# Attention product with v's high and low parts side by side, in a fused attention and LoRA kernel

### What does this kernel compute?

```python
# x: (64, 32, 512) float32
x = x + attn(cond_mix(x, cond))     # per-sample 32x32 channel mix, then attention: 32 query heads, one shared k and v
x = x + ffn(conv(x, cond) + fside)  # 9-tap grouped conv, then W_org plus 8 LoRA experts, mixed per sample

# inside attn, per sample (32 positions, head dimension 16):
q = (h @ Wq).reshape(b, s, 32, 16)
k, v = split(h @ Wkv)               # 16 columns each, shared by all heads
attn = softmax(q @ k.T / 4 + alibi, causal)
out = einsum('bhqk,bkd->bqhd', attn, v).reshape(b, s, 512) @ Wo
```

### Which lines change?

`vdiag` now holds v's high part in its first 64 columns and its low part in the other 64. Two matmuls per product, with the high and the low part of the probabilities, leave two partial sums on partitions 0 to 63 and 64 to 127 of the result. ScalarE copies the lower partial sum to `osum` in SBUF, in two pieces; VectorE adds the other to it; then ScalarE and VectorE split `osum` on 128 partitions at once.

```diff
-        vdiag = sb("vdiag", [P, 2, GB, 2, 4, HD], F32R)
+        vdiag = sb("vdiag", [P, GB, 2, 4, HD], F32R)
+        osum = sb("osum", [P, NQ, DIM])
...
             def attend(b, q):
...
-                    mm = split_mm(avbank[q][:, m // 2, m % 2 * GT:(m % 2 + 1) * GT],
-                                  vs[HI], vs[LO], ps[HI], ps[LO], True, True)
+                    out = avbank[q][:, m // 2, m % 2 * GT:(m % 2 + 1) * GT]
+                    pe.matmul(out, both, ps[HI], start=True, stop=False)
+                    mm = pe.matmul(out, both, ps[LO], start=False, stop=True)
                 mm.then_inc(av_mm, 1)
...
             def out_proj(b, q):
-                pe.wait_ge(o_hi, 2 * (NQ * b + q + 1))
-                pe.wait_ge(o_lo, 2 * (NQ * b + q + 1))
+                pe.wait_ge(o_hi, NQ * b + q + 1)
+                pe.wait_ge(o_lo, NQ * b + q + 1)
...
-            def o_split(b, q):
+            def o_copies(b, q):
                 act.wait_ge(av_mm, NQ * b + q + 1)
                 for half in range(2):
-                    copy(o_part(b, HI, half, q), av_part(half, q)).then_inc(o_hi, 1)
+                    copy(osum_part(half, q), av_part(LO, half, q)).then_inc(o_copy, 1)
+
+            def o_split(b, q):
+                act.wait_ge(o_add, 2 * (NQ * b + q + 1))
+                copy(o_part(b, HI, q), osum_view(q)).then_inc(o_hi, 1)
...
             def front_and_back(g):          # ScalarE
                 b = g - 1
+                o_copies(b, 0)
                 o_split(b, 0)
+                o_copies(b, 1)
                 o_split(b, 1)
                 c1_split(g)
...
-            pool.memset(vdiag[:].bitcast(F32).rearrange("p s b z c d -> p (s b z c d)"), 0.0).then_inc(zeroed, 1)
...
+            def o_total(b, q):
+                for half in range(2):
+                    dve.wait_ge(o_copy, 2 * (NQ * b + q) + half + 1)
+                    dve.tensor_tensor(osum_part(half, q), av_part(HI, half, q), osum_part(half, q), add)\
+                       .then_inc(o_add, 1)
+
             def o_rest(b, q):
-                dve.wait_ge(o_hi, 2 * (NQ * b + q + 1))
-                for half in range(2):
-                    dve.tensor_tensor(o_part(b, LO, half, q), av_part(half, q),
-                                      o_part(b, HI, half, q).bitcast(F32), sub).then_inc(o_lo, 1)
+                dve.wait_ge(o_hi, NQ * b + q + 1)
+                dve.tensor_tensor(o_part(b, LO, q), osum_view(q), o_part(b, HI, q).bitcast(F32), sub)\
+                   .then_inc(o_lo, 1)
...
             def front_and_back(g):          # VectorE
                 b = g - 1
+                o_total(b, 0)
                 o_rest(b, 0)
                 c1_bias(g, False)
+                o_total(b, 1)
                 o_rest(b, 1)
                 attn_residual(b, 0)
```

More of the change, by code:

```diff
@@ L121, in q_half, with av_part @@
             return q_x[:, s, :].rearrange("p (b c s) -> p b c s", b=GB, c=PH)[:, :, 2 * k:2 * k + 2, :]
-        def av_part(half, q):
-            return avbank[q][0:64].rearrange("p a (b h s) -> p h s (a b)", b=2, h=HC)[:, 4 * half:4 * half + 4]
+        def av_part(part, half, q):
+            return avbank[q][64 * part:64 * part + 64].rearrange("p a (b h s) -> p h s (a b)", b=2,
+                                                                 h=HC)[:, 4 * half:4 * half + 4]
         def is_last(b):
@@ L144, in attn_row, with o_part, osum_part, osum_view @@
             return sc[q] if is_last(b) else row[q]
-        def o_part(b, s, half, q):
-            return o_of(b)[64 * half:64 * half + 64, s, :, q * P:(q + 1) * P].rearrange("p h (s b) -> p h s b", b=4)
+        def o_part(b, s, q):
+            return o_of(b)[:, s, :, q * P:(q + 1) * P]
+        def osum_part(half, q):
+            return osum[64 * half:64 * half + 64, q, :].rearrange("p (h s b) -> p h s b", h=4, b=4)
+        def osum_view(q):
+            return osum[:, q, :].rearrange("p (h n) -> p h n", h=4)
         def yt_view(q):
@@ L201, in build @@
             sem("s_rec"), sem("s_norm"), sem("s_tr"), sem("p_hi"), sem("p_lo01"), sem("p_lo23"))
-        av_mm, o_hi, o_lo = sem("av_mm"), sem("o_hi"), sem("o_lo")
+        av_mm, o_copy, o_add, o_hi, o_lo = sem("av_mm"), sem("o_copy"), sem("o_add"), sem("o_hi"), sem("o_lo")
         wo_mm, x1_add = sem("wo_mm"), sem("x1_add")
@@ L316, in _ @@
                 load_weight(n)
-            sp.wait_ge(zeroed, 3)
+            sp.wait_ge(zeroed, 2)
             for h in range(HC):
@@ L453, in attend @@
                     n = 4 * q + m
-                    vs = [vdiag[:, s, n].rearrange("p z c d -> p (z c d)") for s in (HI, LO)]
+                    both = vdiag[:, n].rearrange("p s c d -> p (s c d)")
                     ps = [probsT[:, s, n].rearrange("p a b -> p (a b)") for s in (HI, LO)]
-                    mm = split_mm(avbank[q][:, m // 2, m % 2 * GT:(m % 2 + 1) * GT],
-                                  vs[HI], vs[LO], ps[HI], ps[LO], True, True)
+                    out = avbank[q][:, m // 2, m % 2 * GT:(m % 2 + 1) * GT]
+                    pe.matmul(out, both, ps[HI], start=True, stop=False)
+                    mm = pe.matmul(out, both, ps[LO], start=False, stop=True)
                 mm.then_inc(av_mm, 1)
@@ L547, in _ @@
                 agg_part(c)
-            pe.wait_ge(zeroed, 3)
+            pe.wait_ge(zeroed, 2)
             pe.wait_ge(agg_done, 4)
@@ L843, in v_spread @@
             def v_spread(g):
-                pool.wait_ge(zeroed, 3)
                 pool.wait_ge(v_tr, g + 1)
[L847 to L852, removed]
+                vs = vnat.rearrange("p (s b e) -> p s b e", s=2, e=2 * HD)
+                for s in (HI, LO):
+                    last = pool.tensor_tensor(
+                        vdiag[:, :, s], vs[:, s, :, HD:2 * HD].unsqueeze(2).to_broadcast((P, GB, 4, HD)),
+                        kp("quad").unsqueeze(1).unsqueeze(3).to_broadcast((P, GB, 4, HD)), ALU.mult)
+                last.then_inc(v_ready, 1)
             def heads(ap):
```

### What did one profiled run look like?

The page is one execution under the profiler, slowest core; times in us unless marked ns, Lnnn a source line. Parts: engine busy times, 40 slices in busy tenths (PEclk is TensorE's granted clock), DMA queues, the critical chain, the costliest instruction groups (busy, mean ns, idle before and its releaser), DMA issues.

```text
span 419.0 us, 6661 instructions
## 1 busy us (share of the span) xinstructions
PE 381.1 (91%) x2298; PEld 334.8 (80%) x2298; DVE 295.5 (71%) x506; ACT 144.4 (34%) x263; POOL 184.3 (44%) x156
## 2 busy tenths in 40 slices
PE   2759956999999999999999999999999999979996
PEld 1557845988898888987898889888899789877685
DVE  1895776579846976598658984697659864995343
ACT  3624632234423332423332442333243233233300
POOL 6573795129341762159213933186216821440000
PEclk9968988999999999999999999999999999989999
DMA  8333301310232004300231023201430034000301
GB/s 278 122 125 106 122 29 36 109 56 1 102 107 70 2 37 123 115 0 25 100 100 50 0 100 110 66 0 53 122 100 0 25 102 127 24 2 25 125 2 50
DMA packets 23934, 29.82 MB, mean 71 GB/s; under 512 B 2544, under 2 KB 12784, under 8 KB 23920
## 3 DMA queue, kind: packets, MB, share of 16 engines
q1 hardware_dynamic: 23360, 28.31, 20.8%
q10 hardware_dynamic: 560, 1.32, 0.9%
HBM read 19.13 MB, written 8.39 MB: 66 GB/s over the span
## 4 chain that ended last, share of the span: by engine, by line
PE 52%; DVE 29%; issue 8%; ACT 5%; DMA 3%; POOL 2%; DVEq 0%; ACTq 0%; SPq 0%
PE rows L351 7%; PE rows L353 6%; PE rows L352 6%; PE feat L353 6%; PE feat L351 6%; PE feat L352 6%; DVE soft L1066 4%; DVE ssum L1076 3%; DVE smx L1071 3%; PE aux L351 3%; DVE soft L1089 3%; PE aux L353 3%; PE aux L352 3%; ACT o_h L608 2%; DMA keep<-in_keep 2%
## 5 line engine op out<-in xcount | busy, mean ns | idle before, releaser
L860 POOL TENSOR_TENSOR soft<-soft,smx 128x512 f32<-128x512 f32 x32 | 34.1, 1066 | 85.6 <-DVE smx L1071 84.7
L871 POOL TENSOR_TENSOR soft<-soft,srec 128x512 f32<-128x512 f32 x32 | 36.2, 1134 | 2.1 <-DVE srec L1078 2.1
L351 PE MATMUL feat<-c_y,wd 128*128 128x256 f32 x128 | 36.7, 287 | 0.0
L351 PE MATMUL feat<-c_y,wq 128*128 128x256 f32 x128 | 36.5, 285 | 0.0
L353 PE MATMUL feat<-c_y,wq 128*128 128x256 f32 x128 | 36.3, 284 | 0.0
L352 PE MATMUL feat<-c_y,wq 128*128 128x256 f32 x128 | 36.3, 283 | 0.0
L642 ACT ACTIVATE soft<-soft 128x512 f32<-128x512 f32 x32 | 20.1, 628 | 46.8 <-POOL soft L860 46.8
L352 PE MATMUL feat<-c_y,wd 128*128 128x256 f32 x128 | 36.2, 282 | 0.0
L353 PE MATMUL feat<-c_y,wd 128*128 128x256 f32 x128 | 36.0, 281 | 0.0
L801 POOL TENSOR_TENSOR c_y<-tmp,c_y 128x512 fp32r<-128x512 f32 x14 | 17.7, 1289 | 41.2 <-ACT c_y L608 41.2
L847 POOL TENSOR_TENSOR vdiag<-tmp,keep 128x1024 fp32r<-128x1024 f32 x8 | 16.0, 2005 | 44.7 <-DVE tmp L1040 44.7
(11 more groups left out here) (204 smaller groups left out, 1212.3 us busy)
## 6 DMA issues: line engine op xcount, KB each, us to landing
xin<-swap SPq DMA_DIRECT2D x16, 256.0 KB, 2.7
xin<-in_x SPq DMA_DIRECT2D x7, 512.0 KB, 3.2
x<-in_x SPq DMA_DIRECT2D x14, 256.0 KB, 2.4
swap<-x SPq DMA_DIRECT2D x14, 256.0 KB, 2.3
out<-x SPq DMA_DIRECT2D x14, 256.0 KB, 2.0
kdiag<-soft SPq DMA_DIRECT2D x64, 32.0 KB, 2.0
staging<-in_wq SPq DMA_DIRECT2D x3, 256.0 KB, 8.0
staging<-in_wo SPq DMA_DIRECT2D x3, 256.0 KB, 2.4
```

What stands on the lines that cost most here:

```text
L351: pe.matmul(out, a_hi, b_hi, start=first, stop=False)
L860: pool.tensor_tensor(s, s, smx[:, p, :].unsqueeze(2).to_broadcast((P, 2 * HC, SEQ)), ALU.subtract).then_inc(s_sub, 1)
L871: pool.tensor_tensor(s, s, srec[:, p, :].unsqueeze(2).to_broadcast((P, 2 * HC, SEQ)), ALU.mult).then_inc(s_norm, 1)
```

### How fast was the old version?

| | before |
|---|---|
| median of 3 runs | 420.67 us (419.7 to 420.75) |
| profiled execution, its own time | 420.83 us |
| its span | 419.0 us |
| TensorE matmul busy | 381.1 us (91%) |
| VectorE busy | 295.5 us (71%) |
| GpSimd busy | 184.3 us (44%) |
| ScalarE busy | 144.4 us (34%) |
| chain that ended last | TensorE 52%, VectorE 29%, issue 8%, ScalarE 5% |

### What happened to the run time?

The edit cost 3.9% of the run time.

The changed kernel took 436.82 us (median; 436.11 to 437.77) against 420.71 us for the kernel before on the same chip: ratio 1.0392, 95% interval 1.0358 to 1.0425, 16.1 us slower.

What follows compares the result with a forecast made beforehand. TensorE was taken to idle before the output projection, waiting for the serial ScalarE and VectorE chain: seven groups at 2.1 us, about 15 us, plus about 0.5 us in the last, gave 436 us, range 430 to 442.

Steps and rivals of the forecast that it cites:

- What the shorter product saves is lost in waits: Attention products on TensorE: first product's saving lost waiting for probabilities; second's, at most 0.6 us, before the output projection.
- First projection 1.0 us late: First half's output projection: copies, adds, split and subtract in series move its start from 158.53 to 159.5, 1.0 us late.
- Second projection 2.1 us late: Second half's output projection: c1 bias adds, two adds, split and subtract move its start from 161.42 to 163.55.
- Seven groups at 2.1 us, 15 us: Loop groups: each loses the second projection's 2.1 us because everything later hangs on it, about 15 us over seven.
- The last group, 0.5 us: Last group, which has no overlap: the longer chain adds about 0.5 us.
- The clearing of vdiag is off the path: Removed clearing of the vdiag buffer: claimed not to be on the path; no size given.
- The other side: Rival: probabilities come early, TensorE's shorter products set the pace, two times 0.6 us over eight groups, about 411 us; faster 0.05.

### Why was the prediction right, and which term it lacked?

**The main cause.** The kernel became 16.1 us slower because the output projection waits for a longer chain between ScalarE and VectorE: copies and adds of the two partial sums now stand ahead of the split into high and low parts. With the copies and adds left out and the two-stream product kept, the kernel took 421.29 us against 420.78 us before, no difference. With everything kept, TensorE sat idle 16.9 us ahead of the projection's first matmuls, against 4.1 us before.

**What the shorter product saves is lost in waits: right.** The prediction said so for both halves. In the changed kernel TensorE waits 0.48 us ahead of the second product and 1.53 us ahead of the projection. Four matmuls per half put back into the product (a third stream) took those waits down to nothing and 1.05 us, and the two projections kept their distances from the product (2.73 and 6.62 us, against 2.71 and 6.60 us).

**First projection 1.0 us late: right (0.9 us).** It was worked out from the copies, the adds, one split and one subtract in series, and the distance from the product's start went from 1.80 to 2.71 us. The costs on 128 partitions were taken from those on 64, and the trace of the changed kernel bears it out. Its instructions on the tile osum (duration ns minimum/median/maximum, first and last start):

```profile
L618 ACT ACTIVATE osum<-score x16: 592/593/594, 59.1 to 390.7; 64x512 f32<-64x512 f32 x16
L1117 DVE TENSOR_TENSOR osum<-score,osum x16: 673/683/685, 63.9 to 392.0; 64x512 f32<-64x512 f32 x16
...
L618 ACT ACTIVATE o_h<-osum x14: 629/630/632, 65.3 to 354.4; 128x512 fp32r<-128x512 f32 x14
L1122 DVE TENSOR_TENSOR o_h<-osum,o_h x14: 691/692/693, 66.0 to 355.1; 128x512 fp32r<-128x512 f32 x14
```

Twice the partitions, read from SBUF instead of PSUM, cost 6% more on ScalarE and 1% more on VectorE, so one split on 128 partitions in place of two on 64 about halves that work. Partitions and source changed together, so the rows do not part the two. The Trainium skill (VectorE: DVE Perf Modes, "Why `tensor_reduce` can't reduce along partition axis") says that each of the 128 partition lanes is an independent pipeline. By that rule the number of partitions would not enter VectorE's time, and VectorE's rows agree (683 against 692 ns). Yet nothing of it reached the end, since the sum costs two copies and two adds on 64 partitions first.

**Second projection 2.1 us late: right (1.9 us), and for the reason given.** The prediction had VectorE's c1 bias adds (the bias of the channel mix for the next group's front) stand ahead of the second half's adds, and the distance from the product's start went from 4.69 to 6.60 us. With the adds moved ahead of them, and a third stream that left TensorE's clock up in every loop group after the first, the kernel took 428.46 us (ratio to before 1.0192), against 434.74 us (1.0336) with the third stream alone: this order is some 6 us of the 16. Another 8.3 us remain in that kernel; by its rows most of them are the chain of the first half, which the other order left as it was (some 0.9 us in each of six loop groups). The last 2 us go with TensorE's clock (below).

**Seven groups at 2.1 us, 15 us: right in sum, in part by luck.** From the first product of the first group to that of the last the profiled executions took 331.7 us instead of 316.5 us, 15.2 us more. But some 2 us of that are TensorE's clock, for which the prediction had no term. With the third stream in the product, where every one of these groups had the granted clock that it had before, the same seven groups took 329.65 us, 13.2 us more: 1.4 us in the first, 2.0 us in each of five, 1.7 us in the seventh. So the chain was charged slightly too much, and the clock filled the gap.

**The last group, 0.5 us: right for the chain, without the clock.** From its first product to its FFN base product (its first W_org matmul) it took 25.4 us instead of 23.7 us, 1.7 us more. The first 12 us of that last group in the kernel before, in the one with the third stream, in the changed kernel, in the one with the copies and adds left out, and in the one with both the other order and the third stream (stretch, us, TensorE busy, granted clock, DMA share, GB/s; one fence for each):

```profile
374.63:386.63 12.00, 11.17 (x52) 0.86 0.07 22
```

```profile
388.52:400.52 12.00, 11.03 (x50) 0.86 0.04 14
```

```profile
388.74:400.74 12.00, 9.74 (x38) 0.72 0.03 8
```

```profile
373.57:385.57 12.00, 11.23 (x37) 0.58 0.00 0
```

```profile
382.17:394.17 12.00, 9.77 (x51) 1.00 0.06 18
```

At the clock of the kernel before, 0.86, the kernel with the third stream has the whole chain and took 24.15 us over the last group: 0.4 us more than before, about what was predicted. The one without copies and adds, at 0.58, took 25.4 us, and the one with both edits, at 1.00, took 23.9 us with the whole chain. So about 0.4 us of the 1.7 us are the chain, and the other 1.3 us go with the clock.

**TensorE's clock: the term that was missing.** The changed kernel took 436.82 us, and the one with the third stream, which does more work, 434.74 us. Their ratios to the kernel before have intervals that just overlap (1.0358 to 1.0425 and 1.0305 to 1.0366), so by the medians alone the 2 us are not beyond doubt. The rows give the same sign: the changed kernel has a granted clock of 0.85 in the first group (0.94 with the third stream), 0.96 in two loop groups (1.00) and 0.92 from the last group's product to the end (0.96). These stretches took 1.1, 0.7 and 1.3 us longer. Another loop group took 0.3 us longer at a clock of 1.00 in both, and the first product started 1.9 us earlier; that start varies from kernel to kernel.

**The clearing of vdiag is off the path: the trace bears it out.** In the kernel before, GpSimd cleared it from 4.2 to 6.0 us, while the chain that ended last was a DMA until 10.1 us. The clearing was not put back by itself. The first product starts at 57.0 us instead of 58.15 us in the changed kernel, but at 57.2 to 58.9 us in the four others that lack the clearing, so the start varies by more than that.

**The other side** had TensorE's shorter product set the pace, for 411 us. The kernel with the shorter product and without the added copies and adds is that case, and it kept the loop's period of 45.2 us.

### What carries over to other kernels?

Before taking matmuls out of a product, look at what the next matmuls wait for. Where it is the evacuation (the steps that bring the product out of the matmul result memory, PSUM), fewer matmuls only lengthen the wait, and steps added to the evacuation hold up TensorE, except for the part that runs while TensorE has other work. Where an added chain alternates between two engines, put independent work of the in-order engine into the gaps of the chain and not ahead of it: in the other order one of VectorE's bias adds (0.69 us) ran while ScalarE rounded the high part (0.63 us). And compare kernels with the granted clock beside the time: a gain in one wait can be hidden by a fall of the clock behind another.

### What did the runs show of the hardware?

Behind a wait of 1.5 us TensorE came back at the lower of its two clock levels (1.2 and 2.4 GHz) at times, and at times not. In the kernel with VectorE's order changed, six loop groups had the same wait of about 1.53 us behind the same eight matmuls; behind it three ran 24 projection matmuls in 5.7 us at a granted clock of 1.00, three in 7.2 us at 0.76 to 0.77, with starts 0.43 us apart until the clock rose again. In the changed kernel, with the same wait, two of six fell. With four matmuls more in each half and a wait of 1.05 us (0.66 us in the last), none of the six loop groups fell, nor with the other order as well, and each of those kernels was faster than its twin with less work: 434.74 against 436.82 us, and 428.46 against 436.12 us. The mean granted clock of all their executions fits: 0.941 to 0.956 in the two kernels with falls, 0.961 to 0.976 in the two with four more matmuls. It is not the number of matmuls alone: with the copies and adds left out the product has eight matmuls too, the wait is 0.61 us, and none of six groups fell.

The Trainium skill (TensorE: Matmul & The Clock Gate, "Back-to-back issue gap") gives N / 1.2 ns at the low and N / 2.4 + 2.5 ns at the high level for an isolated matmul of N columns, an estimate of 427 and 216 ns for 512 columns. It gives about 131 ns for 512 columns in a sustained stream of weight loads and matmuls. The trace has such a stream and shows 0.43 us at the low and 0.235 us at the high level: near the isolated gap, and well above the 131 ns. The same page ("A second HAM failure mode: psum-queue depth-cycling") tells of a kernel whose clock went to and fro because TensorE idled briefly between groups of matmuls. The falls here look alike, in that each stands behind a short wait. Why one group falls and the next, with the same wait, does not, stays open.
